# A mixture-of-experts phase whose expert weights each have a place of their own, and a row scaling in two wide operations

**Profiler page.** One profiled execution on the slowest core, in us unless ns is written; L12 is line 12 of the kernel. 1 busy time (PEld: TensorE's weight loads), 2 busy tenths in 40 slices (PEclk: granted clock), 3 DMA queues, 4 the chain that ended last, 5 costly groups with the idle time before them and its releaser, 6 DMA issues.

```text
span 2063.9 us, 28747 instructions
## 1 busy us (share of the span) xinstructions
PE 1661.8 (81%) x10612; PEld 957.0 (46%) x10660; DVE 1346.3 (65%) x3057; ACT 921.3 (45%) x1623; POOL 793.0 (38%) x670
## 2 busy tenths in 40 slices
PE   7787698777888778788688877897778896799767
PEld 4455564322545556343155556642135565565114
DVE  4653447998654445797965545578986553458996
ACT  3443234554445323545445433365444552236643
POOL 2320213777241121575813211156761321115882
PEclk9999899987999989899799989998789999699878
DMA  6003311121000341202100044021200024202110
GB/s 203 1 6 110 98 52 49 39 67 31 11 1 1 104 130 31 67 22 67 31 11 1 5 128 117 15 67 37 72 11 6 1 61 142 62 1 72 57 47 11
DMA packets 91982, 105.42 MB, mean 51 GB/s; under 512 B 7104, under 2 KB 70336, under 8 KB 91584
## 3 DMA queue, kind: packets, MB, share of 16 engines
q1 hardware_dynamic: 89792, 99.37, 16.2%
q0 software_dynamic: 2048, 4.20, 0.7%
HBM read 80.60 MB, written 22.94 MB: 50 GB/s over the span
## 4 chain that ended last, share of the span: by engine, by line
PE 48%; DVE 18%; issue 14%; POOL 7%; ACT 5%; SPq 5%; DMA 4%; DVEq 0%; ACTq 0%; POOLq 0%
PE P L229 9%; DVE M L2024 7%; PE P L1641 5%; POOL M L2094 5%; PE P L1870 4%; SPq L1464 3%; SPq L1465 2%; PE P L1224 2%; DMA W<-in_e 2%; PE P L1229 2%; PE P L1240 2%; PE P L2152 1%; PE P L1817 1%; PE P L218 1%; PE P L969 1%
## 5 line engine op out<-in xcount | busy, mean ns | idle before, releaser
L2024 DVE TENSOR_TENSOR_SCAN M<-P,M 128x512 f32<-128x512 f32 x384 | 446.7, 1205 | 16.2 <-ACT P L1951 13.1
L1870 PE MATMUL P<-M,wt 32*32 32x512 f32 x3072 | 256.5, 736 | 125.2 <-DVE M L2024 95.5
L1951 ACT ACTIVATE P<-M,negA 128x512 f32<-128x512 f32 x384 | 263.0, 690 | 207.1 <-DVE M L2024 206.1
L229 PEld LDWEIGHTS P<-wt,M 128*128 128x128 f32 x2176 | 278.2, 194 | 97.2 <-issue 31.6
L229 PE MATMUL P<-wt,M 128*128 128x128 f32 x2176 | 293.4, 281 | 15.2 <-DVE M L1738 3.5
L2094 POOL TENSOR_TENSOR M<-M 128x512 f32<-128x512 f32 x192 | 239.3, 1282 | 134.2 <-DVE M L2009 99.6
L2094 POOL TENSOR_TENSOR M<-W,M 128x512 f32<-128x512 f32 x192 | 242.7, 1297 | 57.9 <-PE P L1870 57.9
L210 POOL TENSOR_TENSOR st<-st,wt 128x4 f32<-128x4 f32 x64 | 83.8, 1310 | 253.4 <-DVE st L193 253.2
L1870 PEld LDWEIGHTS P<-M,wt 32*32 32x32 f32 x3072 | 38.7, 113 | 280.2 <-DVE M L2024 211.4
L1641 PE MATMUL P<-M,wt 128*128 128x512 f32 x256 | 142.3, 639 | 9.6 <-ACT M L1690 4.8
L1738 DVE TENSOR_TENSOR M<-M,P 128x512 f32<-128x512 f32 x128 | 87.2, 683 | 73.8 <-PE P L1649 41.7
(11 more groups left out here) (344 smaller groups left out, 3284.6 us busy)
## 6 DMA issues: line engine op xcount, KB each, us to landing
W<-in_e SPq DMA_DIRECT2D x152, 192.0 KB
M<-dt SPq DMA_DIRECT2D x48, 256.0 KB, 4.7
M<-xs SPq DMA_DIRECT2D x32, 256.0 KB, 4.4
ys<-M SPq DMA_DIRECT2D x32, 256.0 KB, 2.3
W<-du SPq DMA_DIRECT2D x32, 256.0 KB, 4.9
W<-xh SPq DMA_DIRECT2D x16, 256.0 KB
M<-du SPq DMA_DIRECT2D x16, 256.0 KB, 5.0
xs<-zero SPq DMA_DIRECT2D x2, 1216.0 KB, 8.9
```

Source lines behind the costliest of these rows:

```text
L229: m = e.matmul(out[:, tok(j)], h[:, tok(j)], wgt, start=first and j == 0, stop=last, skip_group_check=True)
L1870: m = e.matmul(t["sums"][i // 2][to:to + 32, :], part("WC", c)[r, r], scan[r, :], start=c == 0, stop=c == 5, tile_position=(32 * i, to))
L1951: e.activation(t["aa"][n % 2][:, :], t["dtr"][i][:, :], EXP, scale=negA[:, c:c + 1]).then_inc(ACT.s, ACT.mark(b, "a3", "aa", n))
L2024: e.tensor_tensor_scan(bb[:, :], t["aa"][n % 2][:, :], bb[:, :], 0.0, MUL, ADD).then_inc(DVE.s, DVE.mark(b, "a3", "scan", n))
```

**Timings so far.**

- median of 3 runs: 2075.65 us (2063.01 to 2077.3)
- profiled execution: time, span: 2065.72 us, 2063.9 us
- mean granted TensorE clock: 0.902
- TensorE matmul busy: 1661.8 us, 81%
- VectorE busy: 1346.3 us, 65%
- ScalarE busy: 921.3 us, 45%
- GpSimd busy: 793.0 us, 38%
- expert weight fetches: 152 of 192 KB

**Reference program.**

```python
def _L1_ffn_ref(hidden_states, router_w, gate_up_proj, down_proj, ...):
    logits = hidden @ router_w.T
    top_vals, top_idx = jax.lax.top_k(logits, K)          # K = 1 of N = 16
    scores = sigmoid(logits at top_idx, -inf elsewhere)
    routed_in = hidden[None, :, :] * scores.T[:, :, None]
    gate_up = jnp.einsum('nth,nhf->ntf', routed_in, gate_up_proj)
    gate, up = jnp.split(gate_up, 2, axis=-1)
    routed_out = jnp.einsum('ntf,nfh->nth', up * jax.nn.silu(gate), down_proj)
    expert_sum = routed_out.sum(axis=0)
    shared = silu(hidden @ shared_gate_w.T) * (hidden @ shared_up_w.T) @ shared_down_w.T
    return shared + expert_sum

# layer 3, twice in each batch
def _rmsnorm(v, w, eps=1e-06):
    return v * lax.rsqrt(jnp.mean(v * v, axis=-1, keepdims=True) + eps) * w
```

**Modification.** The weights of a group get a semaphore of their own for each lane, and 16 of the 19 blocks get a place of their own: eight in W as before, eight in tiles of M that are free in this phase; the last three blocks use the first three places again, after the first group's last matmul. SyncE issues the first group's fetches, the sorted tokens of groups 0 and 1, the fetches of group 1, and then the rest in turn with the remaining tokens, all ahead of the first store. In layer 3 the four scalings of 128x128 become two of 128x256 that read the inverse roots by broadcast. The lists of turns differ on all engines but keep their lengths. On SyncE a lane now takes all its ten turns of this phase in a row everywhere (the old list had, from the second pair of batches on, some turns of the two lanes mixed there: `c027fc` against `c00ffc` now).

```diff
@@ -130,7 +130,7 @@
         tokens_out = [sem(f"tokens_out{s}") for s in range(2)]
         tokens_back = [sem(f"tokens_back{s}") for s in range(2)]
         sorted_in = [[sem(f"sorted_in{s}_{g}") for g in range(-(-NBLK // 4))] for s in range(2)]
-        experts_in = [[sem(f"experts_in{s}_{i}") for i in range(2)] for s in range(2)]
+        experts_in = [[sem(f"experts_in{s}_{g}") for g in range(-(-NBLK // 4))] for s in range(2)]
 
         dt_d, du_d, xh_d = ([nc.dram_tensor(f"{n}{s}", [128, T], f32, kind="Internal").ap() for s in range(2)]
                             for n in ("dt", "du", "xh"))
@@ -1168,13 +1168,14 @@
 
         GROUPS = [range(4 * g, min(4 * g + 4, NBLK)) for g in range(-(-NBLK // 4))]
 
-        def f1_turn(b, g):
-
-            return len(GROUPS) * (b // 2) + g
-
         def f1_weights(b, g, i):
-            n = 4 * (f1_turn(b, g) % 2) + i
-            return lanes[b % 2].W[:, 384 * n:384 * n + 384]
+
+
+            L, k = lanes[b % 2], (4 * g + i) % 16
+            if k < 8:
+                return L.W[:, 384 * k:384 * k + 384]
+            at = 22 * T + 384 * (k - 8) if k < 13 else 19 * T + 384 * (k - 13) if k < 15 else T
+            return L.M[:, at:at + 384]
 
         def f1_tiles(b):
             L = lanes[b % 2]
@@ -1215,10 +1216,9 @@
                 m.then_inc(PE.s, PE.mark(b, "f1", "xsT", g))
 
             def expert(g):
-                n = f1_turn(b, g)
                 yield
                 w.wait_ge(ACT.s, ACT.of(b, "f1", "xsT", g))
-                w.wait_ge(experts_in[b % 2][n % 2], 16 * experts_count(b, g))
+                w.wait_ge(experts_in[b % 2][g], 16 * len(GROUPS[g]) * (b // 2 + 1))
                 w.wait_ge(DVE.s, DVE.of(b, "f1", "sw", g + 3))
                 for i, k in enumerate(GROUPS[g]):
                     m = e.matmul(P[2][:, tok(i)], f1_weights(b, g, i)[:, 0:128], xsT[g % 2][:, tok(i)], start=True, stop=True)
@@ -1450,43 +1450,45 @@
 
             return (b // 2) * len(GROUPS[g % 2::2]) + g // 2 + 1
 
-        def experts_count(b, g):
-
-            n = f1_turn(b, g)
-            return sum(len(GROUPS[t % len(GROUPS)]) for t in range(n % 2, n + 1, 2))
-
         def sp_ffn1(e, w, b):
             L, sorted_x, xsT, y, back = f1_tiles(b)
 
             def fetch(g):
-                n = f1_turn(b, g)
                 for i, k in enumerate(GROUPS[g]):
                     expert = e.value_load(L.eb[0:1, k:k + 1], min_val=0, max_val=15)
-                    e.dma_start(f1_weights(b, g, i), we_d[bass.ds(expert * 128, 128), :]).then_inc(
-                        experts_in[b % 2][n % 2], 16)
-
-            yield
-            w.wait_ge(DVE.s, DVE.of(b, "f1", "eb"))
-            for g in range(2):
-                fetch(g)
-            yield
-            w.wait_ge(tokens_out[b % 2], 64 * (b // 2 + 1))
-            for g in range(len(GROUPS)):
+                    e.dma_start(f1_weights(b, g, i), we_d[bass.ds(expert * 128, 128), :]).then_inc(experts_in[b % 2][g], 16)
+
+            def fetch_sorted(g):
                 k0, k1 = GROUPS[g][0], GROUPS[g][-1] + 1
                 e.dma_start(sorted_x[:, k0:k1, :],
                             xs_d[b % 2][128 * k0:128 * k1, :].rearrange("(k p) c -> p k c", p=128)).then_inc(
                     sorted_in[b % 2][g], 16)
-            for g in range(len(GROUPS) + 1):
-                if g:
-                    k0, k1 = GROUPS[g - 1][0], GROUPS[g - 1][-1] + 1
+
+            yield
+            w.wait_ge(DVE.s, DVE.of(b, "f1", "eb"))
+            fetch(0)
+            yield
+            w.wait_ge(tokens_out[b % 2], 64 * (b // 2 + 1))
+            fetch_sorted(0)
+            fetch_sorted(1)
+            fetch(1)
+            fetch_sorted(2)
+            yield
+            fetch(2)
+            fetch_sorted(3)
+            fetch_sorted(4)
+            yield
+            fetch(3)
+            for g in range(len(GROUPS)):
+                if g == 1:
                     yield
-                    w.wait_ge(ACT.s, ACT.of(b, "f1", "y", g - 1))
-                    e.dma_start(y_d[b % 2][128 * k0:128 * k1, :].rearrange("(k p) c -> p k c", p=128),
-                                v3(y[(g - 1) % 2][:, 0:128 * (k1 - k0)], k1 - k0)).then_inc(y_out[b % 2][(g - 1) % 2], 16)
-                    if g + 1 < len(GROUPS):
-                        yield
-                        w.wait_ge(PE.s, PE.of(b, "f1", "down", g - 1))
-                        fetch(g + 1)
+                    w.wait_ge(PE.s, PE.of(b, "f1", "down", 0))
+                    fetch(4)
+                k0, k1 = GROUPS[g][0], GROUPS[g][-1] + 1
+                yield
+                w.wait_ge(ACT.s, ACT.of(b, "f1", "y", g))
+                e.dma_start(y_d[b % 2][128 * k0:128 * k1, :].rearrange("(k p) c -> p k c", p=128),
+                            v3(y[g % 2][:, 0:128 * (k1 - k0)], k1 - k0)).then_inc(y_out[b % 2][g % 2], 16)
 
 
 
@@ -1760,9 +1762,11 @@
             e.tensor_scalar(st[:, 32:36], st[:, 0:4], 1e-6, None, ADD).then_inc(DVE.s, DVE.mark(b, tag, "ms"))
             yield
             w.wait_ge(POOL.s, POOL.of(b, tag, "rms"))
-            for j in range(4):
-                e.tensor_scalar(y[:, tok(j)], rows[:, tok(j)], st[:, 36 + j:37 + j], None, MUL).then_inc(
-                    DVE.s, DVE.mark(b, tag, "y", j))
+            for i in range(2):
+                half = slice(256 * i, 256 * i + 256)
+                e.tensor_tensor(v3(y[:, half], 2), v3(rows[:, half], 2),
+                                st[:, 36 + 2 * i:38 + 2 * i].unsqueeze(2).to_broadcast([128, 2, 128]), MUL).then_inc(
+                    DVE.s, DVE.mark(b, tag, "y", i))
 
         def pool_rms(e, w, b, tag):
             st = lanes[b % 2].st
@@ -1774,7 +1778,7 @@
             P = lanes[b % 2].P
             for j in range(4):
                 yield
-                w.wait_ge(DVE.s, DVE.of(b, tag, "y", j))
+                w.wait_ge(DVE.s, DVE.of(b, tag, "y", j // 2))
                 e.transpose(P[1][:, tok(j)], y[:, tok(j)], ident).then_inc(PE.s, PE.mark(b, tag, "yT"))
 
         def act_rms(e, w, b, tag, dst, gain):
@@ -2074,7 +2078,7 @@
             yield from pool_rms(e, w, b, "a3")
             yield
             w.wait_ge(w_in[6], 16)
-            w.wait_ge(DVE.s, DVE.of(b, "a3", "y", 3))
+            w.wait_ge(DVE.s, DVE.of(b, "a3", "y", 1))
             e.tensor_tensor(v3(xk[:, :], 4), v3(xk[:, :], 4), over_tokens(wv("a3ob")), ADD).then_inc(
                 POOL.s, POOL.mark(b, "a3", "xkb"))
 
...
             "sync": (191,
-                "400ffc003ffcc027fc003ffcc027fc003ffc8127f8007ffa"),
+                "400ffc003ffcc00ffc003ffcc00ffc003ffc801ff8007ffc"),
```

More of the change, by code:

```diff
@@ L2252, in program @@
             "tensor": (2211,
[L2253 to L2256, removed]
@@ L2257, in program @@
-                "09c2615fff03d50078daa20003daff93a77ffff547f0800001244c03d5ff277f3cede66941e7e1c3e2ff0e1e0f000079e00f"
-                "2003000de16649fddddddfbbde1e93ab3f0197fffff08f8503dfe"),
+                "0100f04a31028837d7f0b3bffcc3f0000002113081ef27bbdf9eecf0c8c500f1bff08725f866dd00000079e0ac803df0d992"
+                "7fb68ddddddf847aa6360f0ab09857c26053e0740d9503ccfa7859fdffff761fe1401e21880000be784d9fd741dfbb3ccd14"
+                "0f7ff84392fe136e8000000079e007be14867f777777ffff741e99d63012e16b09857e1e7a006cb079be4003dafe1f677fff"
@@ L2259, in program @@
+                "f547f080000147803c96effe4c76ede616108078dff84392fc336e800000003cf007be1ac07f777777eeeef787a56e8087c1"
+                "ac242bfc3fe8006cb079be4003daffe4d37ffff547f040000008bc0796ffe1ef3cede6648807863bfe01e0fc336e8000001e"
+                "7803c05f0a607f777777ff776e87abad7ffffffed007c93dfc200"),
             "scalar": (1540,
-                "01085809337633fd8fb000824807b37ebec8fc538f02e70b0d009ffd60411492494009001135fcf7fed7ee962ffffe10e027"
-                "f803de67d9fda7d801089003ff66ff5f448e25f80e70b007e8750214480040029244d207eebfbaaaafffffffff261eaa8003"
@@ L2262, in program @@
-                "de0cffbd589398004253ef6f7bbd911c4bf80e70b007e8768014524925492004237f85cfffbff5bf6962ff0b1eaa8003de1b"
-                "e7f797d8010a4006ff7ceff6c27112fd81ce00fd301f500214924952004229fe2397fffdfffffff1c01ff"),
+                "083c824103fe473f0fb002112007ef3efef68404dc067d96d00bf31fa0028a44024924000213fff7fdb7ee962fff59950058"
+                "177db4b3fbbcf4025cc0023aaefcfdb7b220be033f4b6800fd75002c524925aa002135fc8ac7eff6dff69697fe10e027f803"
+                "de1be7f797d8010a4025dfeceff688026e033ecb6800bf768014524925492004237f84edffb3fee2a5fffe40e027f803de63"
@@ L2264, in program @@
+                "9ffb976c00109406ffbceff6a01196059ecb6803f4da8014524925a4800425ff4e4fffffffffffae3fe00"),
             "vector": (2287,
[L2265 to L2268, removed]
@@ L2269, in program @@
-                "52dff73d55771682dfff578c0be87bf480fff87c85bf80000001e7f407e7fff5fe6ff030091204003bbf53ffebff39e0140a"
-                "03000beaf3cfd4024b5762125249249a5f4a9002aa89bffe73f5fffffff86d5501ffe07e"),
```

(12 more changed lines are left out.)

**Predicted.** TensorE was taken to be short of data, waiting in a fetch loop in layer 1's expert phase. Waits 47, minus 12 given back, plus 5 for layer 3 made 40 us: from 2075.65 to 2035 us, range 2005 to 2068.

**Effect.** Faster: a run takes 4.9% less time than it did.

| | before | after |
|---|---|---|
| median | 2073.25 us (2063.01 to 2077.3, 4 runs) | 1969.7 us (1964.71 to 1972.49, 4 runs) |
| ratio of the times | | 0.9505, 95% interval 0.9463 to 0.9546 |
| span of the profiled execution | 2063.9 us | 1970.7 us |
| TensorE matmul busy | 1661.8 us | 1636.1 us |
| the rest of the span, TensorE idle | 402.1 us | 334.6 us |

The kernel is 4.95% faster, 103 us by the ratio and 93 us by the two spans. The forecast was 2035 us and a gain of 40 us, with a range down to 2005 us.

The account below looks back on a forecast made before the run.

Parts of the forecast that it names:

- the share of the waits that goes: Layer 1 expert phase: of 72.8 us TensorE idling, about 30 of weights' 40.8, 12 of tokens' 21.2, 5 of 10.8 go: 47.
- the matmuls' own time: Expert matmuls on TensorE in layer 1: the prediction's sum had no term for them getting shorter.
- the lists of turns: Interleaving of two batches: no gain priced; only SyncE's new order, one batch's whole phase before the other's fetches, was feared.
- What bounds the kernel there: Layer 1 expert phase: TensorE is short of data, not time; each group loops through last matmul, four fetches, landing, gate matmuls.
- The give-back: Layer 1 experts without pauses meet ScalarE and VectorE waits the loop hid, and SyncE's 21 us a phase stays: 12 us returned.
- SyncE's fixed order: Second batch's fetches start after the first's whole phase: 13.00 us later in three of four pairs, 39 us lost, time 2080.
- Tokens of two groups first: Layer 1 token loads go out behind four fetches instead of eight, about 4.4 us earlier in eight phases: 12 us off.
- Layer 3's wide operations: Layer 3 scaling on VectorE: four of 522 ns become two at 430 ns, 20 us of VectorE; 5 us taken as gain.

**Why the prediction was right in direction and wrong in size.**

**The main cause.** The fetches of the expert weights are issued ahead of the experts, so that the second to fourth of the five groups no longer pass through a loop of last matmul, four issues on SyncE (3.64 us), landing, next matmul. (Only the last group's three fetches still go out behind the first store.) In the layer 1 stretches of the four pairs of batches this and the interleaving that it permits took the sum from 573.3 to 475.4 us, 97.9 us less; the rest of the span became 4.7 us longer, so that 93.2 us are left. With all of the change but the old lists of turns the kernel took 2003.14 us (ratio 0.9657), 71 us less than before. With the fetch put back in the loop and all the rest of the change kept it took 2154.44 us (ratio 1.0407), 185 us more than the changed kernel's 1969.7 us.

The prediction had the path right and its sum too small: it forecast a gain of 40 us and 103 us were measured. Three terms failed, each below: the share of the waits that goes, the matmuls' own time, which stood at nothing, and the lists of turns, which stood at nothing too.

**What bounds the kernel there: right.** The prediction said that TensorE is short of data in this phase and waits for weights in a loop. It waited 40.8 us for weights and 21.2 us for tokens before, and another 10.8 us with no releaser shown; after, only 6.1 us with no releaser shown are left at these matmuls.

**How much of the waits goes: too timid.** The prediction listed these 72.8 us of idling, took off 47 of them and gave 12 back for waits that the loop had hidden. 66.7 of the 72.8 us went, under the new lists; the discount of a third came from no row. The give-back was of the right size: idle before the gate matmuls for ScalarE's copy of the tokens went from 5.7 to 12.0 us, idle before the shared expert's gate matmuls (line 1195 before, 1196 after) for VectorE from 4.9 to 14.9 us, together 16.3 us more. In all, the idle time of TensorE in the stretches fell by 67.5 us.

**The matmuls' own time: left out.** This was the term that the sum did not have. After 4.87 us of idling for weights, the fourth group's eight gate matmuls took 2.07 us in the kernel before; in the kernel after they took 1.13 us behind 1.85 us of idling, and the third group's took 1.06 us behind none. The granted clock around the former was 0.50, the lower of the two levels (1.2 of 2.4 GHz), and it was 1.00 over the same lane's experts in the kernel after. The stretch of the kernel before (us, busy us of TensorE matmul, TensorE weight load, VectorE, ScalarE, GpSimd, then granted clock, DMA share, GB/s):

```profile
194.00:200.00 6.00, 4.87 (x23) 4.87 (x24) 1.56 (x4) 1.19 (x2) 0.00 (x0) 0.50 0.07 24
```

That of the kernel after:

```profile
168.00:200.00 32.00, 26.82 (x201) 22.41 (x197) 19.36 (x65) 11.18 (x22) 6.37 (x7) 1.00 0.57 159
```

Over the four stretches TensorE's busy time fell by 30.4 us at nearly the same count of matmuls. 24.7 us of it are in the expert matmuls themselves, whose rows in the kernel before were these (count, busy us, mean ns of one, idle before):

```profile
L1224 PE MATMUL P<-M,W 128*128 128x128 f32 x304 | 55.6, 338 | 58.0 <-DMA W<-in_e 40.8 <-issue 10.8 <-ACT M L1296 5.7
L1229 PE MATMUL P<-M,W 128*128 128x128 f32 x304 | 49.9, 317 | 0.0
L1240 PE MATMUL P<-W,M 128*128 128x128 f32 x304 | 46.7, 302 | 2.4 <-ACT M L1304 2.3
```

In the kernel after, where the weights lie in W or in M:

```profile
L1224 PE MATMUL P<-M,W 128*128 128x128 f32 x176 | 26.7, 294 | 7.7 <-ACT M L1296 7.6
L1240 PE MATMUL P<-W,M 128*128 128x128 f32 x176 | 24.0, 277 | 2.2 <-ACT M L1304 2.2
L1229 PE MATMUL P<-M,W 128*128 128x128 f32 x176 | 23.7, 276 | 0.0
...
L1224 PE MATMUL P<-M 128*128 128x128 f32 x128 | 17.8, 282 | 10.6 <-issue 6.1 <-ACT M L1296 4.4
L1240 PE MATMUL P<-M 128*128 128x128 f32 x128 | 17.8, 284 | 0.0
L1229 PE MATMUL P<-M 128*128 128x128 f32 x128 | 17.5, 282 | 0.0
```

The same 912 matmuls have 127.5 us of busy time in all, against 152.2 us. The kernel before had a row from which this could have been estimated: its other matmuls of this shape (line 229) took 281 ns in the mean, and at 281 ns instead of 338, 317 and 302 ns the expert matmuls would have been 34.7 us shorter. So the idle 67.5 and the busy 30.4 us make the 97.9. The Trainium skill describes this loop on its page TensorE: Matmul & The Clock Gate, in the section "HAM oscillation — how this bites in real kernels": a matmul loop that waits for DMA at every tile falls back to the slow clock at every tile, and pays for that beside the wait itself. This trace agrees in part: of the 14 times that eight gate matmuls came behind a wait for weights in the kernel before (one of the waits put down to "issue"), they took 2.05 to 2.08 us seven times, 1.43 to 1.62 us three times and 1.13 to 1.16 us four times.

**The lists of turns: not priced.** The prediction took the new lists as a detail and feared only that SyncE now works through one batch's whole phase before the other's. They are half of an interaction. On the old code the new lists cost 107 us (2176.89 us, ratio 1.0511 to the kernel before); on the new code they gain 32 us (from 2003.14 to about 1970 us by the ratios 0.9657 and 0.9505). In the first pair of batches the old list of TensorE puts more of the other lane's mixer matmuls (lines 932, 907, 908, 1000, 1007) between two groups of experts, work that fills a wait for weights. The new list puts the groups close together. With weights that come late the idling before the gate matmuls then grows to as much as 7.6 us a time and the clock in the stretches falls to 0.83. With weights that are there, a group follows the other in 5.1 us. The prediction took SyncE's fixed order as a risk of up to 39 us, 13.00 us in three pairs, from a row of twelve fetches on SyncE; four of these twelve were the earlier lane's own. It cost nothing visible: in all four pairs of the kernel after, the earlier lane's last store was out before the later lane knew its experts (in the third pair at 1161.60 and 1166.47 us), and the later lane's first fetch went out 0.9 to 1.4 us after that. SyncE's order alone under otherwise old lists was not tried.

**Tokens of two groups first: 12 us forecast, no gain measured.** The prediction took 12 us off the waits for tokens, as their loads go out behind four fetches instead of eight. With the weights of both groups ahead of the tokens again, and the rest of the change kept, the kernel took 1970.28 us against 1969.7 us (ratios 0.9514 and 0.9505). TensorE waited 8.0 us for tokens, where the changed kernel shows no such wait; but it no longer had the 6.1 us without a releaser at the gate matmuls. The layer 1 stretches grew by 4.2 us and the rest shrank by 4.5 us. Of the 21.2 us of waits for tokens in the kernel before, 13.2 us go away even without this part.

**Layer 3's wide operations: not contradicted, but the price of one was wrong.** The prediction took 5 us, from wide operations at the 430 ns of the norm's. With the four narrow ones put back the kernel took 1978.61 us, ratio 0.9545 (0.9522 to 0.9568) against 0.9505 (0.9463 to 0.9546), about 8 us with intervals that overlap: the part is worth anything from nothing to about 18 us. A wide operation took 788 ns in the mean:

```profile
L1767 DVE TENSOR_TENSOR M<-M,st 128x256 f32<-128x256 f32 x32 | 24.0, 788 | 4.6 <-POOL st L1775 4.4
```

So VectorE is busy 24.0 us with them, for 29.6 us with the narrow ones before, which is 5.6 us less and not the 20 us of the prediction's sum. The norm's own operations of this shape went from 430 to 485 ns, and VectorE's busy time as a whole did not move (1346.3 and 1345.9 us). Why they take longer stays open.

What stays open is how the 32 us that the new lists add on the new code split into parts: between the two kernels TensorE's idle time in the stretches falls from 72.3 to 55.3 us and its busy time from 440.8 to 420.1 us, and no run separated one engine's list from another's. Nor did a run take the early fetch alone, without the wide operations and the new order of the tokens, under the old lists.

**What to carry to other kernels.**

Price a recurring wait of TensorE twice: the idle time itself, and the matmuls behind it, if their mean lies above that of the same shape without a wait (338 before against 289 ns after for the gate matmuls here; 30.4 us of busy time beside 67.5 us of idle time). The page Perfetto Trace Analysis of the Trainium skill says under "Optimization Strategy" that the same gap repeating on an engine that should be saturated can mean too few buffers for the next tile; here the gap repeated at each group, and places for 16 of 19 blocks instead of 8 closed it only together with fetches issued ahead: with the 16 places kept and the fetches back in the loop the kernel took 2154.44 us. A fixed interleaving of two streams of work is fitted to the latencies of its time: when a latency goes, do the interleaving again (it gave another 32 us), and never judge the new order on the old code, where it lost 107 us.

**What the runs showed of the hardware.**

A matmul of one shape could take twice as long in a stretch with idling: eight of 128x128 took 2.04 to 2.07 us in three kernels behind waits of 4.87, 7.25 and 7.33 us, and 1.06 to 1.16 us for the earlier lane of the first pair of batches of the changed kernel. The length of the one wait just ahead did not decide it alone. Two rows of the kernel before, from the same lane:

```profile
1213.44 2.08 PE L1224 MATMUL P<-M,W 128*128 128x128 f32 x8 [1.79 <-DMA W<-in_e]
...
1225.83 1.16 PE L1224 MATMUL P<-M,W 128*128 128x128 f32 x8 [3.07 <-DMA W<-in_e]
```

In the stretches of six kernels the granted clock was lower where there was more idle time: 0.93 to 0.97 at 55 us of idling in all (the changed kernel, and the one with the weights of two groups first), 0.89 to 0.96 at 72 us, 0.87 to 0.93 at 123 us, 0.82 to 0.85 at 188 and 194 us. Over the whole execution the mean clock was 0.902 before and 0.903 after, so the mean of the whole execution does not show such a change.
